# Decoder of two post-norm layers on eight cores: fillers at TensorE's head, row groups in the first cross attention, the last scan and the experts' end

### What is the reference?

```python
# 32 sequences x 128 tokens x 128 features; context 77 tokens; 16 heads of 8 in the cross attentions
x = _layernorm(x + _L0_attn_ref(x, ...))            # causal attention, 16 heads of 64
x = _layernorm(x + _L0_xattn_ref(x, ctx, ctx, ...)) # cross attention with a learned temperature
x = _layernorm(x + _L0_ffn_ref(x, ...))             # 8 linear experts, top 2
x = _layernorm(x + _L1_attn_ref(x, ...))            # mamba: 256 channels, 16 states, scan over 128 tokens
x = _layernorm(x + _L1_xattn_ref(ctx, ctx, x, mask, ...))
x = _layernorm(x + _L1_ffn_ref(x, ...))             # 2 shared parts and 8 gated experts

# first cross attention
scores = einsum('bhqd,bhkd->bhqk', Q, K) / sqrt(8)
mean_sim, max_sim, entropy_proxy = ...              # features of the scores and of softmax(scores)
t = exp(clip(mlp(features)))
attn = softmax(qk / (2 t)); out = attn @ V @ Wo.T + bo
# mamba
h = dA_t * h + dBu_t;  y = sum over states of h * c_t
# gated experts
for e in range(8): y += (silu(xs @ w1[e].T + b1[e]) @ w2[e].T + b2[e]) * (xs @ w3[e].T + b3[e]) * mask
```

### What was edited?

Four places. (1) The seven fillers before the first projection are gone. (2) The first cross attention's score matmuls read only the 32 rows that hold the four heads of their group, in place of 128; ten fillers are added around the last sequence's transpose, query and scores. (3) The last scan of the mamba stage is two scans of 512 columns; the product with C of its first half goes to GpSimd, the second stays on VectorE. (4) GpSimd also adds expert 6's product, so TensorE adds that sum and only the last product; the last expert's outer matmul has another bank and stands ahead of the output's second half, and the last additions go half by half.

```diff
         pe.wait_ge(c.cleared, ZEROS)
-        keep_warm(c, pe, outT_bank, 7)
         for ch in range(3):
             project(0, ch)
...
+def rows_of(q):
+
+    return slice(q * HC * XD, (q + 1) * HC * XD)
...
         for q in range(NC // 2):
-            h = half * XH // 2 + q * HC
-            last = pe.matmul(self.score_banks(j, half)[:, q, :, :], self.qT[:, j * P:(j + 1) * P], c.keys[:, j, h:h + HC, :],
+            h, rows = half * XH // 2 + q * HC, rows_of(half * NC // 2 + q)
+            last = pe.matmul(self.score_banks(j, half)[:, q, :, :], self.qT[rows, j * P:(j + 1) * P], c.keys[rows, j, h:h + HC, :],
                              start=True, stop=True)
...
         if tempered:
+            keep_warm(c, pe, bank(6), 6)
             first.turn(pe, B - 1)
+            keep_warm(c, pe, bank(6), 2)
             first.scores(pe, B - 2, 1)
             first.query(pe, B - 1)
+            keep_warm(c, pe, bank(6), 2)
...
-    def read_unit(engine, k, done):
+    def read_unit(engine, k, done, halves=range(2)):
...
+        pool.wait_ge(scanned, U)
+        pool.wait_ge(c_loaded[3], 32)
+        read_unit(pool, LAST, read_done, halves=range(1))
...
-                if k < LAST:
+                if k < LAST or half == 0:
                     pe.wait_ge(read_done, 2 * k + half + 1)
                 else:
-                    pe.wait_ge(last_read_done, half + 1)
+                    pe.wait_ge(last_read_done, 1)
...
-            dve.tensor_tensor_scan(state[:, k % R, :], decay[:, k % R, :], drive_banks(k), 0.0,
-                                   ALU.mult, ALU.add).then_inc(scanned, 1)
+            for some in (slice(0, 2 * W),) if k < LAST else (slice(0, W), slice(W, 2 * W)):
+                dve.tensor_tensor_scan(state[:, k % R, some], decay[:, k % R, some], drive_banks(k)[:, some], 0.0,
+                                       ALU.mult, ALU.add).then_inc(scanned, 1)
...
-        dve.wait_ge(scanned, U)
+        dve.wait_ge(scanned, U + 1)
         dve.wait_ge(c_loaded[3], 32)
-        read_unit(dve, LAST, last_read_done)
+        read_unit(dve, LAST, last_read_done, halves=range(1, 2))
...
-    SUMMED = E - 2
+    SUMMED = E - 1
...
-    out_bank = [bank(0)] * (E - 1) + [bank(1)]
+    out_bank = [bank(0)] * (E - 1) + [h_bank[1]]
...
             if 1 <= e < E - 1:
                 pe.wait_ge(product_done, e)
-            elif e == E - 1:
-                pe.wait_ge(masked, E - 1)
...
-        def accumulate_experts():
-
-            for e in range(SUMMED - 1, E):
-                if e < SUMMED:
-                    pe.wait_ge(added, SUMMED - 1)
-                    source = expert_sum[:, e % 2, :]
-                else:
-                    pe.wait_ge(product_done, e + 1)
-                    source = product[:, e % 2, :]
-                for j in range(B):
-                    last = pe.matmul(y_of(j), source[:, j * P:(j + 1) * P], c.w["ident"], start=False,
-                                     stop=(e == E - 1 and j + 1 in (B // 2, B)))
-                    if e == E - 1:
-                        last.then_inc(y_done, 1)
+        def accumulate_experts(half):
+            pe.wait_ge(product_done, E)
+            for j in HALVES[half]:
+                pe.matmul(y_of(j), product[:, (E - 1) % 2, j * P:(j + 1) * P], c.w["ident"], start=False, stop=False)
+            pe.wait_ge(added, SUMMED - 1)
+            for j in HALVES[half]:
+                pe.matmul(y_of(j), expert_sum[:, (SUMMED - 1) % 2, j * P:(j + 1) * P], c.w["ident"], start=False,
+                          stop=(j == HALVES[half][-1])).then_inc(y_done, 1)
...
+        outer(E - 1)
         start_y(1)
         for s in range(NSH):
             accumulate_shared(s, 1)
-        outer(E - 1)
-        accumulate_experts()
+        for half in range(2):
+            accumulate_experts(half)
```

More of the change, by code:

```diff
@@ L1550, in y_of @@
         return bank((6, 7, 2, 3)[j])[:, 0:P]
-    def read_unit(engine, k, done):
+    def read_unit(engine, k, done, halves=range(2)):
         unit = UNITS[k]
-        for half in range(2):
+        for half in halves:
             some = unit.half_states(half)
@@ L1716, in project_out @@
             else:
-                pe.wait_ge(scanned, U)
+                pe.wait_ge(scanned, U + 1)
             for j in sequences:
```

### What did one profiled run look like?

The page is one execution under the profiler, slowest core; times in us unless marked ns, Lnnn a source line. Parts: engine busy times, 40 slices in busy tenths (PEclk is TensorE's granted clock), DMA queues, the critical chain, the costliest instruction groups (busy, mean ns, idle before and its releaser), DMA issues. The chain is left out here.

```text
span 281.1 us, 4741 instructions; the slowest of 8 cores (277.6 to 281.1 us)
## 1 busy us (share of the span) xinstructions
PE 249.7 (89%) x1676; PEld 173.9 (62%) x1676; DVE 206.7 (74%) x389; ACT 153.7 (55%) x297; POOL 118.6 (42%) x120
## 2 busy tenths in 40 slices
PE   7979999978777788999979999899989979999992
PEld 4665979766543245765766776678856666534461
DVE  0555787768589859756866999999978976556754
ACT  2435656553458357824659895998004663554420
POOL 9022232312358356232413687998723222221431
PEclk9997999999999999999998999999999999999998
DMA  6998100000000000000002806000000000000001
GB/s 158 308 310 300 25 0 3 0 2 0 0 1 2 0 0 1 2 2 2 2 0 27 286 12 263 38 0 3 1 0 0 2 0 2 2 1 0 0 0 37
DMA packets 5894, 12.63 MB, mean 45 GB/s; under 512 B 1744, under 2 KB 3440, under 8 KB 5744
## 3 DMA queue, kind: packets, MB, share of 16 engines
q1 hardware_dynamic: 5728, 12.08, 13.6%
q10 hardware_dynamic: 144, 0.26, 0.3%
HBM read 11.73 MB, written 0.29 MB: 43 GB/s over the span
## 5 line engine op out<-in xcount | busy, mean ns | idle before, releaser
L1559 POOL TENSOR_TENSOR m_state<-m_state,m_c_wide 128x512 f32<-128x512 f32 x30 | 37.2, 1275 | 8.5 <-DMA m_c_wide<-m_c_scratch 6.4
L1888 DVE TENSOR_TENSOR_SCAN m_state<-m_decay,psum 128x1024 f32<-128x1024 f32 x16 | 36.2, 2281 | 1.2
L259 POOL TENSOR_TENSOR probs<-probs,row_inv 128x512 f32<-128x512 f32 x16 | 16.5, 1044 | 47.8 <-DVE row_inv L497 47.8
L1702 PE MATMUL psum<-m_state,w_constants 128*128 128x256 f32 x128 | 30.9, 383 | 0.7 <-DVE m_state L1559 0.4
L66 PE MATMUL psum<-zeros 128*128 128x512 bf16 x99 | 27.0, 397 | 3.1 <-POOL zeros L251 1.3
L101 POOL TENSOR_TENSOR rstd<-var_eps,minus_half 128x1 f32<-128x1 f32 (+1 forms) x18 | 11.0, 610 | 42.1 <-DVE var_eps L94 42.0
L1702 PEld LDWEIGHTS psum<-m_state,w_constants 128*128 128x128 f32 x128 | 23.1, 190 | 5.3 <-POOL m_state L1559 1.5
L1791 ACT ACTIVATE m_decay<-m_delta,m_minus_a 128x254 f32<-128x254 f32 (+1 forms) x56 | 24.7, 524 | 1.3 <-DVE m_state L1888 1.3
L419 ACT ACTIVATE probs<-probs 128x512 f32<-128x512 f32 x16 | 10.1, 630 | 19.8 <-DVE probs L488 19.7
L486 DVE TENSOR_REDUCE row_max<-psum 128x4 f32<-128x512 f32 x16 | 11.1, 691 | 11.7 <-PE psum L298 8.6
L1044 ACT ACTIVATE x_probsT<-psum 77x512 f32<-77x512 f32 x32 | 17.1, 588 | 3.7 <-PE psum L941 3.7
(11 more groups left out here) (280 smaller groups left out, 598.3 us busy)
## 6 DMA issues: line engine op xcount, KB each, us to landing
m_c_wide<-m_c_scratch SPq DMA_DIRECT2D x8, 512.0 KB, 7.4
w_gated<-in_gated SPq DMA_DIRECT2D x1, 1936.0 KB, 20.5
w_mamba<-in_mamba SPq DMA_DIRECT2D x1, 1013.0 KB, 15.1
w_cross<-in_cross SPq DMA_DIRECT2D x1, 519.5 KB, 8.7
w_experts<-in_experts SPq DMA_DIRECT2D x1, 516.0 KB, 13.0
w_queries<-in_queries SPq DMA_DIRECT2D x2, 256.0 KB, 4.4
w_values<-in_values SPq DMA_DIRECT2D x1, 512.0 KB, 6.9
w_a_out<-in_a_out SPq DMA_DIRECT2D x1, 512.0 KB, 9.4
```

Of the source, the lines that this page charges most:

```text
L259: pool.tensor_tensor(probs[:, q % 4, :, :], probs[:, q % 4, :, :], row_inv[:, q % 4, :].unsqueeze(2).broadcast_to([P, 4, P]), ALU.mult).th ...
L1559: engine.tensor_tensor(part, part, rows, ALU.mult).then_inc(done, 1)
L1702: last = pe.matmul(sum_of(h, unit.block), c.w["ident"], columns, start=False, stop=(k > LAST - 2 * TD and half == 1 and i == len(some) - 1 ...
L1888: dve.tensor_tensor_scan(state[:, k % R, :], decay[:, k % R, :], drive_banks(k), 0.0, ALU.mult, ALU.add).then_inc(scanned, 1)
```

### How fast was the old version?

| what | value |
|---|---|
| time, median of 3 runs | 282.83 us |
| the profiled execution's own time, its span | 282.9 us, 281.1 us (core 7; the others 277.6 to 280.5) |
| busy share of PE / DVE / ACT / POOL | 89% / 74% / 55% / 42% |
| granted TensorE clock of core 7, mean | 0.983 |
| first filler at the head, its seven | from 1.31 us, 3.17 us |
| first projection's weight load | 4.57 us, after a wait for the DMA of xT |
| third projection's first matmul | 7.70 us, after a wait for the DMA of w_queries |
| product of the last expert but one (L2159) | 271.29 us, 0.74 us |

### What happened to the run time?

New time over old: 0.9929, so faster.

The changed kernel takes 280.74 us (median of 22 runs) against 282.87 us for the kernel before in the same comparison (22 runs): a ratio of 0.9929, 95% interval 0.9913 to 0.9945, which is 2.0 us less. Some executions are slower, most of them with one die at a lower granted clock, and are in no ratio and no mean span here, so that the ratio is not quite that of the two medians. The profiled execution has a span of 281.3 us on core 0, but 276.1 to 279.2 us on the other seven; before, the slowest core had 281.1 us and the others 277.6 to 280.5.

A forecast was written before the change was run, and what follows sets the result against it. No engine was taken to bound the whole span; at each of four places a chain through VectorE ends last. The terms gave 282.8 - 0.5 - 0.4 - 1.1 = 280.8 us; 280.9 us was expected, between 279.3 and 282.9 us.

The forecast's parts named there:

- The first cross attention: First cross attention: two 32-row groups overlap, four score matmuls fall from 1.3 to about 0.7 us; term -0.5 us.
- the end of the gated experts: Experts' end: eight of 16 product matmuls leave, first half closes before the second; statistics start near 274.1 us; term -1.1 us.
- Mamba's end: Mamba stage's end: first half scanned first and read by GpSimd, so TensorE's last sum starts 0.36 us earlier; term -0.4 us.
- the ten new fillers fit about into idle time: First cross attention: the ten added fillers take about only idle time; no term of their own in the sum.
- The head: Kernel's start without seven fillers: first scores about 1 us later, at most 2, absorbed by VectorE's wait; term 0.
- The room of 2.48 us: Kernel's start: VectorE idles 2.48 us until x lands at 18.67 us, so it has room for later first scores.
- The strongest way to the other side: Start and cross attention: lower clock and fillers delaying the last query cost 2 plus 1 us, outweighing gains: 283.8 us.

### Why was the prediction right, and which of its terms were not?

The prediction was 280.9 us, between 279.3 and 282.9, as a sum of 0 at the head, 0.5 us less in the first cross attention, 0.4 us less at the mamba stage's end and 1.1 us less at the experts' end. The kernel took 280.74 us, by the ratio of 0.9929 2.0 us less than before.

**The main cause is the end of the gated experts**, a bit over half of the gain. From the last gate product of the mamba stage to the first statistics of the output all 8 cores take 67.56 to 67.58 us where they took 68.61. With this part of the change alone the kernel took 283.4 us beside 284.03 us on the same chip, and the mean span of its cores fell by 1.07 us. The forecast of 1.1 us was right in size. How it shared the cause was loose: it named first that eight of the 16 matmuls on products leave TensorE. With GpSimd's sum of seven products kept, but the additions in the old order, the stretch was 68.46 us. So in the old order taking the eight away, and moving the last outer matmul, is worth 0.15 us, because TensorE then waits 0.47 us for GpSimd's sum. The new order is worth 0.89 us: the last product is added while the sum is still on its way, and the first half of the output is closed before the second is touched, so that four matmuls instead of twelve lie between the sum and the fixed chain of statistics, norm and store. Which of its two parts brings how much was not measured.

**Mamba's end** was forecast at 0.4 us by a last sum that follows the one before without a gap. From the start of the last scan to the last gate product all 8 cores take 4.63 to 4.65 us where they took 5.08 to 5.10, 0.45 us less, and the gap of 0.36 us is gone. What the forecast left unsaid is how much hangs on the split scan. With the scan in one piece and GpSimd still reading a half, TensorE waited 1.48 us for GpSimd's product (1.77 us), the stretch was 6.20 us, and the kernel took 282.39 us beside 282.62 us before the change.

**The first cross attention** was forecast at 0.5 us, with four score matmuls down from 1.3 to 0.7 us. They take 0.79 us, and the chain through VectorE is 0.56 us shorter on a core without losses (0.76 us up to the sum of the queries, 0.20 us given back after it). The mechanism was right; that the net came so near to 0.5 us is partly luck, as the 0.20 us was not in the forecast. The Trainium skill's page "TensorE: Matmul & The Clock Gate" says, in the section on packing small matmuls, that matmuls on different row groups run at the same time in the array; the trace agrees, with 0.79 us for four matmuls of 32 rows instead of 1.20 to 1.30 us of 128.

The step that failed is the sentence that the ten new fillers fit about into idle time, with nothing on either side of the sum. They do two things. They delay: with them and with 128-row matmuls the chain took 0.4 to 0.6 us longer than with the old first cross attention, on the four cores where the two compare. And they hold the clock: without them, and with 32-row matmuls, the granted clock between 75 and 90 us was 0.66 to 0.77 on all eight cores where it is 1.00 with them, eight score matmuls took 2.25 us on one of them, and the mean span was only 1.03 us under the kernel before. With both sets of fillers in place it was 1.85 us under on the same chip, and the experts' end alone had brought 1.07 us there. So the ten fillers are worth about 0.8 us (standard error 0.2), an estimate that takes the head's seven as worth nothing. The profile shows only half of that as a longer chain; where the rest goes stays open. The forecast had the clock as the way to a slower kernel, not as what the fillers hold up.

It also missed a collision. The chain through VectorE moved against GpSimd's folds of the exponentials, and a product of four elements that took 0.20 to 0.24 us now takes 0.41 us on most cores and 2.30 us on two of eight, where it ends with GpSimd's last operation (on core 0 at 92.46 and 92.44 us). GpSimd was folding beside it before the change too; the product then started 0.14 to 0.16 us ahead of GpSimd's next operation and now starts 0.33 to 0.37 us ahead. What lets it pass that point on two cores, and on one more in five profiles of 40 cores, stays open. The Trainium skill's page "SBUF — State Buffer", in the section on SBUF's two sides, has VectorE and GpSimd share a pair of ports as an exclusive lock, taken by a VectorE operation with two inputs from SBUF. The trace fits that: this product reads two tiles in SBUF. It also shows more than one operation's wait, since three GpSimd operations passed in those 2.30 us. That the lock is the mechanism was not tested by itself.

**The head** was forecast as about 1 us later to the first scores and 0 at the end. From the first projection to the first scores it is 0.7 us more (5.41 against 4.73 us), and the wait of VectorE for x takes it up where there is one. With the seven fillers put back VectorE waited 2.27 us for x on one core, and without them, in a kernel that also leaves out the ten new ones, only 0.46 us and for TensorE, on the same core and chip; both went on at 19.1 to 19.2 us. The room of 2.48 us was read from the slowest core alone: of the other seven, five had 0.44 to 1.89 us and two none, and in the mean the first probabilities times V start 0.28 us later after the change. With the fillers back the mean span was 1.85 us (standard error 0.2) under the kernel before, so the head is worth nothing that these runs can tell from zero. It may clip a rare loss: in the profile of before one core of eight waited 2.58 us, ran at a granted clock of 0.72 from 22 to 28 us and was about 2 us later than the others' mean. That was seen once and stays open.

The strongest way to the other side, a cold head and a clock that falls in the cross attention, did not come about. Two smaller losses did: 1.3 us on cores 0 and 2 by the collision, and 0.8 us on cores 3 and 5, where the clock fell behind a wait of 0.94 us. Another core had the same wait and kept its clock, so the wait alone does not explain the fall.

### What carries over to other kernels?

Where a fixed chain closes a kernel, what counts is when its first piece may start. Finish one half of an accumulation entirely before the other is touched, and put what is ready ahead of what is still awaited; here that order was worth 0.89 us, and taking half of the matmuls away without it 0.15 us. Handing a piece of work to a slower engine needs its start moved forward by what it takes longer: the split of the scan made the handover a gain, without it the handover was a loss. And when matmuls get shorter, look at what TensorE does in the time that becomes free, as the shorter set can lose to a lower clock what it won.

### What did the hardware show that had not been expected?

- A VectorE product of 4 elements beside GpSimd's running folds ends less than 0.1 us after the start of GpSimd's next operation on 37 of 40 cores, whether that is 0.14 us away (it takes 0.20 us), 0.36 us (0.42 us) or 0.81 us (0.87 us). On the other three it takes 2.30 us and lets two such starts pass.
- GpSimd's product of 512 columns takes 1.77 us instead of 1.26 us when VectorE's product of the same kind starts 0.05 us ahead of it.
- Between two chips the same kernel before differed by 1.4 us (284.03 against 282.62 us). On the slower one the granted clock between 15 and 30 us lay at 0.83 to 0.86 on cores 0 to 3 and at 0.90 to 0.93 on cores 4 to 7, with all four kernels that were profiled there.
